# GpSimd adds the first chunk's products of two states ahead of TensorE's transposing add-up, and the side steps of all engines are placed anew

## The chip, the cores and the metric

One NeuronCore of a Trainium2 chip. The metric is the device time in microseconds of one execution; the median of three runs stands for a kernel. All data are fp32.

## The reference

A small vision tower over 64 images, each of 256 tokens of width 192. What matters here is the first block, a selective state-space layer with 384 channels and 32 states:

```
delta = softplus(xp[..., 64:])                     # [b, t, 384]
dA  = exp(delta[..., None] * A)                    # [b, t, 384, 32]
dBx = (delta * xc)[..., None] * Bm[:, :, None, :]
h   = dA_t * h + dBx_t                             # scan over the tokens t
y_t = einsum('bdn,bn->bd', h, C_t)                 # sum over the 32 states n
y   = y + xc * D;  y = y * silu(z);  return y @ Wout.T + residual
```

Ahead of it stand the gather of pixels, an embedding (3 to 192), a normalisation and a causal convolution of 7 taps. Behind it stand a ternary linear layer, a second, smaller state-space layer of which only a closed form of the states is needed, with a convolution of 4 taps, and a mixture of eight experts and a shared one, with normalisations between.

## The kernel before

A unit is two images, 512 tokens; there are 32 units. The state-space layer of a unit is the main loop: 32 states n times 3 chunks c of 128 channels are 96 slots (in the code a sub-step a = 3n + c), each over a tile of 128 channels x 512 tokens. In each slot:

- ScalarE makes `decay` = exp(delta * A) (L963) and a third of `sT`, delta * x * B with tokens on the partitions (L974).
- TensorE transposes a chunk of `sT` into the PSUM bank `D`, the fill: four matmuls (`fill`, L706). Two banks.
- VectorE scans along the tokens, `h` from `decay` and `D` (`scan`, L1338).
- GpSimd multiplies `h` of two slots at once, a block, with the replicated row of C (`weigh`, L1488, 128x1024). Blocks go through four buffers of `h`.
- TensorE transposes the product and adds it to the PSUM bank `y[c]`, the add-up: four matmuls with the identity (`add_up`, L721). The sum over the 32 states is made here. It stands four slots behind the scan.

When a unit's last slot is done VectorE takes y[c] over (`tail`). Everything else is a side step: the embedding, first convolution and projections of the unit ahead (with `delta`, `soft0` to `soft2`, `duT`), the second layer of the unit behind, and the experts of that unit and of the one behind it. In steady state all four compute engines and the DMA queue SP run a body of 96 slots, and each has its own table of side steps in `AT`. A number there modulo 96 is the slot and its quotient says how many units behind (negative: ahead) the unit is that it serves. Each engine's queue is in order, and a side step at slot j stands between the loop's own instructions of that slot; a step that waits holds what is behind it in its queue. For example, TensorE's body is, for each slot j: fill of j + 1, the side steps of j, add-up of j - 4. GpSimd's is `weigh` of the block of slots j - 2 and j - 1, for even j, then the side steps. Three PSUM banks T serve the side steps (`BANK`).

The waits of the loop: the fill of a waits until the scan of a - 2 is done; the scan waits for its fill and decay, and at a block's first slot for the add-ups of the block four before; `weigh` waits for the block's second scan and, every third block, for the DMA of C's rows (`c_rep`); an add-up at a block's first slot waits for `weigh`. `prenorm`, `norm0` to `norm4`, `bias`, `rstd` and `mul0` to `mul7` (an expert's hidden tile times its routing weights, which the DMA `crep` spreads over the partitions into one buffer) are GpSimd's side steps. `rstd` steps wait for VectorE's statistics (`mv`), `mul` for its `crep`. After the second convolution (`w_in` on TensorE, `tap1` and `gate1` on VectorE, `tanh1` on ScalarE) the states' closed form is a chain of small dependent operations between ScalarE and VectorE: `xd`, `xd_log`, `dt0` to `dt2`, `decay` (the step), `states0` to `states8`. The unit ahead has the chain `embed`, `norm0`, `x0T`, `xz`, `tap0`, `gate0`, `delta`, `exp`, `soft`, `duT`.

Of the kernel before, what the change touches and what calls it, by code (L numbers as in the profile page):

```python
# [15 lines left out]
ALU, ACT, AX = mybir.AluOpType, mybir.ActivationFunctionType, mybir.AxisListType  # L16
# [10 lines left out]
CI = DI // 128  # L27
# [6 lines left out]
SUM_BEHIND, TAIL_BEHIND = 4, 5  # L34
NH = 5
# [10 lines left out]
def columns(widths):  # L46

    at, start = {}, 0
    for name, w in widths:
# [69 lines left out]
}  # L119
BANK = {"actT0": 1, "actT1": 0, "actT2": 0, "outproj0": 1, "outproj1": 1, "x1T0": 0, "x1T1": 2, "ffn0": 1,  # L120
# [7 lines left out]
PLAN = {e: [[(name, a // SUBS) for name, a in at.items() if a % SUBS == j] for j in range(SUBS)] for e, at in AT.items()}  # L128

# [13 lines left out]
def build(nc, pixels, curve, p128, p96, fold, out, units=UNITS):  # L143
    ctx = ExitStack()
    with ctx:
# [156 lines left out]
        summed = Signal("summed", SUBS)  # L302
# [136 lines left out]
        def _(pe):  # L439
# [269 lines left out]
            def add_up(U, a):  # L709
# [8 lines left out]
                if s == 0:  # L718
                    pe.wait_ge(*weighted.of(U, b + 1))
# [285 lines left out]
        def _(dve):  # L1005
# [13 lines left out]
            def tail(V, c):  # L1019

                dve.wait_ge(*summed.of(V, SUBS - CI + c + 1))
                part = gz[:, V.parity, :, c * 128:(c + 1) * 128]
                v.tensor_tensor(part, y[c][:, :].rearrange("p (k d) -> p k d", k=TILES), part, ALU.mult).then_inc(gated.sem, 1)
# [308 lines left out]
            def scan(U, a):  # L1332
                b, s = a // NG, a % NG
                dve.wait_ge(*filled.of(U, a + 1))
                dve.wait_ge(*decay_ready.of(U, a + 1))
                if s == 0 and (b >= NX or U.has_previous):
                    dve.wait_ge(*summed.of(U, NG * (b + 1 - NX)))
                v.tensor_tensor_scan(h[:, b % NX, s, :], decay[:, a % NA, :], D[a % ND][:, :], 0.0, ALU.mult,  # L1338
                                     ALU.add).then_inc(scanned.sem, 1)
# [53 lines left out]
        def _(pool):  # L1393
# [88 lines left out]
            def weigh(U, b):  # L1482
# [5 lines left out]
                g_.tensor_tensor(h[:, b % NX], h[:, b % NX], row, ALU.mult).then_inc(weighted.sem, 1)  # L1488

# [96 lines left out]
```

## Time and profile before

| | |
|---|---|
| median of three runs | 6524.67 us (6522.2 to 6525.53) |
| profiled execution | 6527.77 us, span 6526.0 us |
| mean granted clock of TensorE | 0.975 |
| busy: TensorE, weight loads | 6115.6 us (94%), 4677.3 us (72%) |
| busy: VectorE, ScalarE, GpSimd | 5522.4 us (85%), 5546.2 us (85%), 4968.8 us (76%) |
| first scan, last scan | at 117.7 us and 6331.9 us |

Busy time is the union of an engine's instructions. Matmuls are pipelined, and those of a full stream are shown overlapping, so the distance from start to start is what one costs there. On VectorE and ScalarE too neighbours overlap by about 0.1 us. The windows of the rows below are cut at the starts of scans of units 15 to 17: unit 16's slot 0 starts at 3211.74 us, slot 48 at 3301.56, slot 56 at 3322.50, slot 64 at 3343.16, slot 80 at 3374.57, and unit 17's slot 0 at 3406.72; unit 15's slot 80 at 3179.59.

### The profile page before, as it was taken

The numbers are of one execution on the slowest core, as the hardware profiler recorded it, in microseconds if no ns is written. First come the engines' busy times: TensorE is split into PE (matmuls) and PEld (weight loads), VectorE is DVE, ScalarE is ACT, GpSimd is POOL, SyncE is SP. The second block draws the span as 40 slices with busy tenths as digits, with TensorE's granted clock in tenths as the row PEclk, the third lists the DMA queues.
The fourth block names the chain that finished last, engine by engine and source line by source line (L and its number), as shares of the span: only waits on it lengthen the run. The fifth ranks groups of instructions, "written<-read, shape, count | busy, mean of one in ns | idle before, by whom it ended". The sixth has DMA issues, their size and how long they took to land.

```text
span 6526.0 us, 104479 instructions
## 1 busy us (share of the span) xinstructions
PE 6115.6 (94%) x37468; PEld 4677.3 (72%) x37468; DVE 5522.4 (85%) x7864; ACT 5546.2 (85%) x9861; POOL 4968.8 (76%) x2790
## 2 busy tenths in 40 slices
PE   5899999999999999999999999999999999999986
PEld 3667777777777777777777777777777777777763
DVE  4888888888888888888888888888888888888873
ACT  4988898888898888898888898888898888888861
POOL 3777887777887777887777887777887777887772
PEclk8999999999999999999999999999999999999997
DMA  2111111111111111111111111111111111111110
GB/s 62 53 51 50 59 61 59 55 57 51 58 62 59 55 56 52 58 62 59 55 55 52 59 62 59 55 52 52 62 62 59 55 50 54 61 61 57 56 52 21
DMA packets 131265, 364.45 MB, mean 56 GB/s; under 512 B 14016, under 2 KB 30816, under 8 KB 130528
## 3 DMA queue, kind: packets, MB, share of 16 engines
q1 hardware_dynamic: 130656, 357.57, 16.2%
q8 instruction: 302, 4.95, 0.3%
q14 instruction: 211, 1.73, 0.1%
q0 software_dynamic: 96, 0.20, 0.0%
HBM read 342.31 MB, written 15.40 MB: 55 GB/s over the span
## 4 chain that ended last, share of the span: by engine, by line
PE 49%; ACT 21%; POOL 11%; DVE 10%; issue 6%; DMA 3%; DVEq 0%; POOLq 0%; SPq 0%; ACTq 0%
PE D L706 10%; PE y L721 10%; PE T L586 8%; ACT decay L963 6%; POOL h L1488 5%; ACT sT L974 5%; DVE h L1338 5%; PE T L658 4%; DMA crep<-cw_dram 3%; PE T L573 3%; PE T L616 2%; PE T L527 2%; PE T L628 2%; POOL hid L1458 2%; PE T L461 2%
## 5 line engine op out<-in xcount | busy, mean ns | idle before, releaser
L1338 DVE TENSOR_TENSOR_SCAN h<-decay,D 128x512 f32<-128x512 f32 x3072 | 3680.5, 1213 | 669.0 <-PE D L706 651.8
L1488 POOL TENSOR_TENSOR h<-h,c_rep 128x1024 f32<-128x1024 f32 x1536 | 3625.0, 2370 | 792.0 <-DVE h L1338 789.0
L963 ACT ACTIVATE decay<-delta,w 128x510 f32<-128x510 f32 x3072 | 2198.5, 716 | 376.5 <-DVE h L1338 355.4
L974 ACT ACTIVATE sT<-duT,Bt 128x384 f32<-128x384 f32 x4096 | 2375.5, 605 | 45.4 <-PE D L706 45.4
L721 PEld LDWEIGHTS y<-w,h 128*128 128x128 f32 x12288 | 1504.3, 142 | 748.1 <-issue 704.1
L706 PE MATMUL D<-w,sT 128*128 128x128 f32 x12288 | 1872.8, 275 | 126.9 <-DVE h L1338 92.3
L721 PE MATMUL y<-w,h 128*128 128x128 f32 x12288 | 1867.2, 274 | 7.1 <-POOL h L1488 6.2
L706 PEld LDWEIGHTS D<-w,sT 128*128 128x128 f32 x12288 | 1428.0, 142 | 201.3 <-DVE h L1338 125.7
L586 PE MATMUL T<-xeT,w 96*128 96x512 f32 x2304 | 1168.3, 602 | 10.6 <-DVE hid L1259 5.8
L586 PEld LDWEIGHTS T<-xeT,w 96*128 96x128 f32 x2304 | 375.3, 192 | 211.2 <-issue 187.0
L1458 POOL TENSOR_TENSOR hid<-hid,crep 128x512 f32<-128x512 f32 x256 | 326.4, 1275 | 189.9 <-DMA crep<-cw_dram 168.3
L573 PE MATMUL T<-w,hid 128*128 128x192 f32 x2304 | 435.4, 331 | 25.0 <-POOL hid L1458 24.7
L1283 DVE SCALAR_TENSOR_TENSOR T<-convin,w,T 128x512 f32<-128x512 f32 x576 | 426.5, 740 | 3.6 <-ACT T L873 2.0
L573 PEld LDWEIGHTS T<-w,hid 128*128 128x128 f32 x2304 | 374.8, 192 | 51.8 <-issue 26.8
L616 PE MATMUL T<-S,w 96*128 96x512 f32 x384 | 225.0, 685 | 71.9 <-ACT S L861 71.9
L658 PE MATMUL T<-xc,w 128*128 128x512 f32 x576 | 284.1, 604 | 6.5 <-DVE xc L1291 5.3
L1464 POOL TENSOR_TENSOR delta<-delta,S 128x512 f32<-128x512 f32 x96 | 122.9, 1280 | 187.4 <-DVE S L1307 187.4
L1407 POOL TENSOR_TENSOR rstd<-mv,w 128x4 f32<-128x4 f32 x128 | 26.0, 203 | 306.1 <-DVE mv L1015 306.1
L855 ACT ACTIVATE hid<-T 128x512 f32<-128x512 f32 x288 | 168.4, 585 | 102.4 <-PE T L573 53.6
L628 PE MATMUL T<-w,S 96*128 96x384 f32 x512 | 229.0, 577 | 8.6 <-DVE gz L1300 6.4
L1259 DVE SCALAR_TENSOR_TENSOR hid<-hid,T 128x512 f32<-128x512 f32 x288 | 192.7, 669 | 42.5 <-ACT hid L855 42.2
L1265 DVE TENSOR_TENSOR hid<-hid,T 128x512 f32<-128x512 f32 x288 | 192.4, 668 | 38.1 <-PE T L586 38.1
(176 smaller groups left out, 6416.3 us busy)
## 6 DMA issues: line engine op xcount, KB each, us to landing
c_rep<-c_dram SPq DMA_DIRECT2D x512, 512.0 KB, 3.6
crep<-cw_dram SPq DMA_DIRECT2D x256, 256.0 KB, 3.3
result<-xe SPq DMA_DIRECT2D x32, 384.0 KB, 2.5
w<-in_p SPq DMA_DIRECT2D x1, 2807.5 KB, 11.3
w<-in_p SPq DMA_DIRECT2D x1, 2745.0 KB, 23.2
c_dram<-rows SPq DMA_DIRECT2D x32, 64.0 KB, 1.6
tokc<-tok_dram SPq DMA_DIRECT2D x64, 3.0 KB
h<-in_fold SPq DMA_DIRECT2D x1, 672.0 KB, 23.5
```

Source lines behind the costliest of these rows:

```text
L573: last = mm(two(bank)[:, k % 2, :], hid[:, e % NH, tok(k)], w2[:, e, :], start=(e == ROUNDS[r][0]), stop=(e == ROUNDS[r][-1]))
L586: last = mm(T[bank][:, :], w[:, c, e * INTER:(e + 1) * INTER], xeT[:, c, :], start=(c == 0), stop=(c == KM - 1))
L628: last = mm(T[bank][:, 0:DI], x0T[:, c, tok(k)], win[:, c, DI:], start=(c == 0), stop=(c == KM - 1))
L658: last = mm(T[bank][:, :], wx_d[:, c, m * 128:(m + 1) * 128], xc[:, c, :], start=(c == 0), stop=(c == CI - 1))
L706: last = nc.tensor.transpose(D[a % ND][:, tok(k)], sT[:, n % NS, k, c * 128:(c + 1) * 128], ident)
L721: last = mm(y[c][:, tok(k)], h[:, b % NX, s, tok(k)], ident, start=False, stop=(n == DS - 1 and k == TILES - 1), is_transpose=True, skip_g ...
L963: f(halves(decay[:, a % NA, :])[:, :, 1:], halves(delta[:, U.parity, c, :])[:, :, 1:], ACT.Exp, scale=a_neg[:, c, n:n + 1]).then_inc(decay ...
L974: last = f(sT[:, n % NS, k, :], duT[:, U.parity, k, :], ACT.Copy, scale=Bt[:, U.parity, k, n:n + 1])
L1283: v.scalar_tensor_tensor(halves(T[bank][:, :]), convin0[:, :, t:t + L], cw0[:, m, t:t + 1], halves(T[bank][:, :]), ALU.mult, ALU.add).then ...
L1338: v.tensor_tensor_scan(h[:, b % NX, s, :], decay[:, a % NA, :], D[a % ND][:, :], 0.0, ALU.mult, ALU.add).then_inc(scanned.sem, 1)
L1458: g_.tensor_tensor(hid[:, e % NH, :], hid[:, e % NH, :], crep[:, :], ALU.mult).then_inc(expert_scaled.sem, 1)
L1488: g_.tensor_tensor(h[:, b % NX], h[:, b % NX], row, ALU.mult).then_inc(weighted.sem, 1)
```

## The change

For chunk 0 (`PRE = (0,)`) the add-up of an even state (the first of a pair, slots 0, 6, 12, ...) is left out. GpSimd adds that state's product to the next state's product (slots 3, 9, 15, ...) right after the multiplication of the block that holds the latter, and TensorE's add-up of the latter carries both. Per unit 16 add-ups of 96 go and 16 additions of 128x512 come. Their count is kept by a new semaphore, `paired`; the scan that reuses the first one's buffer waits for it.

```diff
+PRE = (0,)
...
+def first_of_pair(a):
+    return a % CI in PRE and a // CI % 2 == 0
+def second_of_pair(a):
+    return a % CI in PRE and a // CI % 2 == 1
...
-        summed = Signal("summed", SUBS)
+        paired = Signal("paired", joins(SUBS))
+        summed = Signal("summed", sums(SUBS))
...
                     last.then_inc(diag_in.sem, 1)
-                if s == 0:
+                if first_of_pair(a):
+                    return
+                if second_of_pair(a):
+                    pe.wait_ge(*paired.of(U, joins(a + 1)))
+                elif s == 0 or first_of_pair(a - 1):
                     pe.wait_ge(*weighted.of(U, b + 1))
...
                 if s == 0 and (b >= NX or U.has_previous):
-                    dve.wait_ge(*summed.of(U, NG * (b + 1 - NX)))
+                    dve.wait_ge(*summed.of(U, sums(NG * (b + 1 - NX))))
+                    for k in range(NG * (b - NX), NG * (b + 1 - NX)):
+                        if first_of_pair(k):
+                            dve.wait_ge(*paired.of(U, joins(k + CI + 1)))
...
                 g_.tensor_tensor(h[:, b % NX], h[:, b % NX], row, ALU.mult).then_inc(weighted.sem, 1)
+                for s in range(NG):
+                    a = NG * b + s
+                    if second_of_pair(a):
+                        mine, other = h[:, b % NX, s, :], h[:, (a - CI) // NG % NX, (a - CI) % NG, :]
+                        pool.wait_ge(*weighted.of(U, b + 1))
+                        g_.tensor_tensor(mine, mine, other, ALU.add).then_inc(paired.sem, 1)
```

(`sums(a)` and `joins(a)` count the add-ups and the additions up to slot a.)

The tables `AT` and `BANK` are replaced. Most steps move by a few slots. The steps that move far, or that the text below speaks of, by slot (the number of `AT` modulo 96), before and after:

| engine | step: slot before, slot after |
|---|---|
| TensorE | up4a 93, 1; w_in0a 39, 45; w_in1a 41, 47; w_in2a/b 43/44, 48/49; down10a/b and down11a/b 46, 50/51; xda/b/c 47/47/48, 52/54/54; down13a/b 49, 57; x0T0/1 50, 58/59; xz0a 52, 61; w_outs1 60, 65; xz1a 60, 68; embed1 21, 33; delta2a/b/c 78/78/79, 79/80/80; cwT 89, 92; duT2 90, 89 |
| ScalarE | w_in0/1/2 41/43/45, 47/48/50; tanh1_0/1/2 43/46/47, 49/52/53; xd, xd_log, decay 49, 55/56/58; embed1 21, 38; x0T0/1 50, 58/59; soft 80, 82; cwT 89, 93 |
| VectorE | tap1_00 to gate1_2 42 to 47, 48 to 54; res410 48, 57; dt0 to dt2 50, 58; states0 to states8 51 to 56, 60 to 63; tap0_00 to tap0_25 57 to 70, 63 to 74; route5 to route8 77 to 79, 81 to 83; soft0/1/2 82/83/87, 84/84/84; route16 86, 86 |
| GpSimd | mul0 to mul4 0/4/6/9/10, 1/5/8/11/14; mul5/6/7 28/39/45, 42/46/49; rstd0 19, 20; norm1 20, 24; rstd1 33, 37; prenorm 35, 38; rstd_pre 27, 42; norm0 47, 53; norm2 48, 57; bias 50, 59; rstd4, norm4 51/53, 64; rstd3, norm3 60/61, 66; soft0/1/2 83/83/86, 84/85/86 |
| SP | crep0 0, 94 (of the unit before); crep5/6/7 16/30/35, 44/46/50; img 5, 14; rows 83, 81; cw 93, 92; store 53, 62 |

In the new table TensorE's two thirds of `delta2` and VectorE's `route5` to `route8` are at or behind slot 80. One line of each kind as it stands in the diff:

```diff
-           "soft1": -13, "soft2": -10},
+           "norm2": 153, "bias": 155, "rstd4": 256, "norm4": 256, "rstd3": 162, "norm3": 162, "soft0": -12,
+           "soft1": -11, "soft2": -10},
```

## Rows read from the trace of the kernel before

**Rows 1.** Windows: us of the window, each engine's busy us (instructions), clock, DMA

```profile
3179.59:3301.56 121.97, 121.74 (x784) 95.20 (x783) 104.77 (x138) 109.32 (x191) 103.97 (x61) 1.00 0.18 62
...
3301.56:3374.57 73.01, 66.09 (x390) 49.29 (x389) 67.26 (x110) 63.80 (x119) 51.21 (x28) 0.98 0.15 50
...
3211.74:3406.72 194.98, 187.83 (x1172) 144.49 (x1171) 172.03 (x246) 173.12 (x308) 155.17 (x87) 0.99 0.17 57
```

**Rows 2.** Window of slots 56 to 63 of unit 16

```profile
3322.50:3343.16 20.66, 18.22 (x118) 14.97 (x119) 20.19 (x33) 16.15 (x30) 14.07 (x9) 1.00 0.13 42
```

**Rows 3.** Who waited for whom, whole span: us, times, longest

```profile
POOL h L1488 <- DVE h L1338: 789.0, 594, 10.6
...
DVE h L1338 <- PE D L706: 651.8, 865, 14.4
...
POOL rstd L1407 <- DVE mv L1015: 306.1, 96, 18.5
...
POOL hid L1458 <- DMA crep<-cw_dram: 168.3, 102, 34.9
```

**Rows 4.** Timeline of TensorE around slot 46: start, us, what, count

```profile
3293.11 1.02 PE L504 MATMUL T<-xT,w 96*128 96x512 f32 x2
...
3293.97 0.60 PE L721 MATMUL y<-w,h 128*128 128x128 f32 x4
...
3294.41 0.60 PE L706 MATMUL D<-w,sT 128*128 128x128 f32 x4
...
3295.72 2.77 PE L573 MATMUL T<-w,hid 128*128 128x192 f32 x16
...
3298.32 0.60 PE L721 MATMUL y<-w,h 128*128 128x128 f32 x4
```

**Rows 5.** Groups by line and form: count, busy us, mean ns, idle before

```profile
L1078 DVE SCALAR_TENSOR_TENSOR T<-small,w,T 128x512 f32<-128x512 f32 x288 | 213.6, 742 | 5.3 <-ACT T L800 3.9
...
L1085 DVE SCALAR_TENSOR_TENSOR act<-T,act 128x512 f32<-128x512 f32 x96 | 65.3, 680 | 2.1 <-ACT T L810 1.2
...
L809 ACT ACTIVATE act<-T 128x512 f32<-128x512 f32 x96 | 56.8, 592 | 20.3 <-DVE T L1078 20.3
...
L1419 POOL TENSOR_TENSOR S<-S,rstd 128x768 f32<-128x768 f32 x32 | 46.9, 1467 | 2.5
```

**Rows 6.** Timeline of GpSimd, one soft step

```profile
3381.40 1.27 POOL L1464 TENSOR_TENSOR delta<-delta,S 128x512 f32<-128x512 f32 x1 [1.43 <-DVE S L1307]
...
3382.75 1.27 POOL L1467 TENSOR_TENSOR S<-delta,xc 128x512 f32<-128x512 f32 x1
```

**Rows 7.** Timeline of VectorE and GpSimd at the start, the soft steps

```profile
100.31 2.96 DVE L1307 SCALAR_TENSOR_TENSOR S<-S 128x512 f32<-128x512 f32 x3 [16.86 <-ACT S L933]
...
101.08 1.64 POOL L1464 TENSOR_TENSOR delta<-delta,S 128x512 f32<-128x512 f32 x1 [51.99 <-DVE S L1307]
```

**Rows 8.** What TensorE's add-ups (L721) waited for

```profile
  POOL h L1488: 29.4, 89
```

**Rows 9.** Timelines of VectorE, GpSimd and TensorE around one block

```profile
3231.78 1.22 DVE L1338 TENSOR_TENSOR_SCAN h<-decay,D 128x512 f32<-128x512 f32 x1 [0.39 <-PE D L706]
...
3233.79 1.28 POOL L1458 TENSOR_TENSOR hid<-hid,crep 128x512 f32<-128x512 f32 x1 [0.85 <-DMA crep<-cw_dram]
...
3235.02 7.04 POOL L1488 TENSOR_TENSOR h<-h,c_rep 128x1024 f32<-128x1024 f32 x3
...
3237.68 0.60 PE L721 MATMUL y<-w,h 128*128 128x128 f32 x4
```

**Rows 10.** GpSimd's multiplications (L1488): min/median/max ns, and one of them

```profile
L1488 POOL TENSOR_TENSOR h<-h,c_rep x1536: 2348/2370/2411, 120.1 to 6333.2; 128x1024 f32<-128x1024 f32 x192
...
3290.06 2.38 POOL L1488 TENSOR_TENSOR h<-h,c_rep 128x1024 f32<-128x1024 f32 x1 [1.54 <-DVE h L1338]
```

**Rows 11.** The drain, a window after the last scan

```profile
6331.90:6526.00 194.10, 127.39 (x424) 79.74 (x422) 57.95 (x136) 29.13 (x52) 48.59 (x43) 0.78 0.08 25
```

**Rows 12.** A window near slot 53 of another unit

```profile
1156.00:1165.00 9.00, 7.54 (x19) 4.54 (x20) 6.67 (x10) 6.89 (x13) 8.03 (x5) 0.62 0.13 44
```

More of the change, by code:

```diff
@@ L69, with count, sums, joins @@
 AT = {
[49 rows of a table removed]
-}
-BANK = {"actT0": 1, "actT1": 0, "actT2": 0, "outproj0": 1, "outproj1": 1, "x1T0": 0, "x1T1": 2, "ffn0": 1,
[6 rows of a table removed]
[50 rows of a table added]
+}
+BANK = {"actT0": 1, "actT1": 2, "actT2": 0, "outproj0": 2, "outproj1": 2, "x1T0": 0, "x1T1": 1, "ffn0": 1,
[6 rows of a table added]
         "down10": 1, "down11": 0}
 PLAN = {e: [[(name, a // SUBS) for name, a in at.items() if a % SUBS == j] for j in range(SUBS)] for e, at in AT.items()}
+def first_of_pair(a):
+    return a % CI in PRE and a // CI % 2 == 0
+def second_of_pair(a):
+    return a % CI in PRE and a // CI % 2 == 1
+def count(which, a):
+    per_unit = sum(which(k) for k in range(SUBS))
+    return sum(which(k) for k in range(a % SUBS)) + a // SUBS * per_unit
+def sums(a):
+    return a - count(first_of_pair, a)
+def joins(a):
+    return count(second_of_pair, a)
 class Unit:
@@ L1019, in tail @@
             def tail(V, c):
-                dve.wait_ge(*summed.of(V, SUBS - CI + c + 1))
+                dve.wait_ge(*summed.of(V, sums(SUBS - CI + c + 1)))
                 part = gz[:, V.parity, :, c * 128:(c + 1) * 128]
```

108 rows, old and new, of tables (AT, BANK) are left out of this document.

## The prediction, made before the changed kernel was run

> **What bounds the kernel now.** I read the page first: TensorE is busy for 94% of the span, ScalarE and VectorE for 85% each, GpSimd for 76%, and the chain that ended last runs over all four, so no engine alone sets the end. Then I cut one unit of the steady loop out of the trace (unit 16, from its first scan to the next unit's first scan) and split the loop in two at places where the balance turns. The long stretch, slots 80 to 47 of the next unit (64 slots), takes 122.0 us, and TensorE is busy for 121.7 of them: it is the bound there, with GpSimd at 104.0. The short stretch, slots 48 to 79 (32 slots), takes 73.0 us; TensorE is busy for 66.1 only, VectorE for 67.3, and none is full [rows 1]. In its slots 56 to 63 TensorE is idle for 2.4 us of 20.7 while VectorE is busy for 20.2 [rows 2]. So the kernel is TensorE-bound for two thirds of a unit and bound by VectorE and by the small dependent operations for one third. The waits say the same from the other side: GpSimd waits 789 us for scans, VectorE 652 us for fills [rows 3].
>
> **What is removed.** An add-up of one state and chunk is four matmuls. In a full TensorE stream it takes 0.44 us from its start to the next group's start (3293.97 to 3294.41), not the 0.60 us it is shown busy [rows 4]. Sixteen of 96 per unit go: 16 x 0.44 = 7.0 us a unit, 4.7 of them in the long stretch and 2.3 in the short one. Over 32 units that is 225 us, the most that the removal itself can give.
>
> **What is added.** Sixteen GpSimd additions per unit of 128x512 by 128x512. The trace has that form: 1.27 us, and 1.35 us from start to start when the second waits for the first (3381.40 to 3382.75) [rows 6]. The addition waits for its block's multiplication in the same way, so 1.35 x 16 = 21.6 us a unit, 14.4 in the long stretch and 7.2 in the short one. GpSimd goes from 155.2 [rows 1] to 176.8 us a unit. TensorE's own demand in start-to-start terms is less than its busy time; with 187.8 busy less 7.0 the two are near each other, and GpSimd is no longer the engine with room.
>
> **What is moved.** Reading the old against the new slots, these cross the border between my stretches. TensorE: w_in2, down10, down11 and two thirds of xd go from the long to the short stretch, 8 matmuls of 512 columns at 0.43 us (0.86 us for two) and 16 of 192 at 0.16 (2.60 us for 16) [rows 4] = 6.0 us; two thirds of delta2 go back, 4 of the first kind, 1.7 us; net 4.3. VectorE: nine tap1 and three gate1, 9 x 0.74 + 3 x 0.68 = 8.7 us [rows 5], against route5 to route8 going back (about 2.0 us by estimate, small operations); less some 0.09 us of overlap for each of 8 more instructions, net 6.0. ScalarE: w_in1, w_in2 and the three tanh1, ten operations of the size of the one at 0.59 us, by estimate up to 0.7 for those with a factor and a bias, 6.3 us [rows 5], less ten overlaps, 5.3. GpSimd: mul7 (1.28 [rows 9]) and norm0, two operations of 1.47 [rows 5], 4.2 us. On SP the store, crep5 to crep7 and img move with their users; the write of the routing weights (cw) now stands ahead of the next unit's first c_rep transfer, in slot 92 instead of behind it in 93. Two GpSimd slots separate that transfer from its use, so I count nothing, and if it were late it would cost a wait of 1 to 2 us a unit, inside the bounds below.
>
> **The long stretch after.** TensorE 121.7 - 4.3 - 4.7 = 112.7 us. GpSimd 104.0 - 4.2 + 14.4 = 114.2 us. So GpSimd passes TensorE here. It can be late for a while: between the end of a block's second scan and TensorE's first use of the block there is a room that varies. In the tightest place I found the scan ended at 3233.0, the multiplication (delayed by an expert's one that waited for its DMA) ran 3235.0 to 3237.4, TensorE took it at 3237.68: a room of 2.3 us beside the 2.4 us multiplication [rows 9]. In a loose place the multiplication starts at 3290.06 and TensorE's use at 3298.32 [rows 4, 10], 5.9 us after its end. Today all waits of add-ups for GpSimd are 29 us in 89 times over the whole span [rows 8]. With a lateness of up to some 5 us carried into the short stretch, where GpSimd has time, the floor is TensorE's 112.7 and the 0.3 us that it idles today, 113.0; without any, and with GpSimd's own idle time behind VectorE and the crep DMAs kept (306 us and 168 us over the span, 15 us a unit, of which perhaps half stays) [rows 3], it is 114.2 + 7 = 121. I take 116, nearer the floor because those waits shrink by themselves when GpSimd comes late to them: -6.0 us, bounds -9.0 and -1.
>
> **The short stretch after.** TensorE 66.1 + 4.3 - 2.3 = 68.1, VectorE 67.3 + 6.0 = 73.3, ScalarE 63.8 + 5.3 = 69.1, GpSimd 51.2 + 4.2 + 7.2 = 62.6. VectorE alone fills the old 73.0. If all its idle time (5.7 us) goes, the stretch takes 73.3 (+0.3); if all stays, 79.0 (+6.0). The chain of state operations (dt, decay, states0 to states8) and the embedding's chain (x0T, xz, tap0) are squeezed into slots 55 to 75, which keeps some of that idle time. I take 77, +4.0.
>
> **The three soft operations.** VectorE's soft0 to soft2 stood apart and now stand in one slot, so the second and third run while GpSimd works on the first. The trace shows that pairing once, at the start: three of them took 2.96 us instead of 3 x 0.68, and GpSimd's addition 1.64 instead of 1.27 [rows 7]. That is +1.0 us on VectorE and +0.4 on GpSimd per unit, in a place where VectorE has room: I count +0.3, bounds 0 and +1.1. The Trainium skill (GPSIMD Engine Reference, 1. Specifications) says GpSimd shares its SBUF interfaces with VectorE and contends with VectorE instructions that have two SBUF inputs; the startup rows agree. The scans, with one operand in PSUM, are not of that kind, and GpSimd's multiplications beside them keep to 2348 to 2411 ns [rows 10].
>
> **Sum.** -6.0 + 4.0 + 0.3 = -1.7 us a unit. The time to the first scan, unit 0 with its lighter side work, and the drain after the last scan (194.1 us, TensorE busy for 127.4) [rows 11] have the same dependences as before; I count 0 for them, within 10 us. Thirty-one units give -53 us. The profiled execution took 6527.8 us (span 6526.0), so 6475; it lay 3 us above the median of the runs, so about 6471.
>
> **Rivals.**
> 1. TensorE's gain comes whole: GpSimd's lateness is always covered and the short stretch keeps its time. -9.0 + 1.5 = -7.5 us a unit, 6292 us. For it: TensorE's long full stretch and the few waits for GpSimd. Against it: VectorE's 73.3 us. Chance 0.2.
> 2. The other side: GpSimd becomes the bound of the long stretch. From the point where its lateness passes the room of some 5 us, the add-ups wait, with them fills and scans, since all stand in order in TensorE's queue. The long stretch then takes 120.5 (-1.5), the short one 77 (+4.0): +2.5 us a unit, 6602 us. For it: 114.2 against 112.7, and the tight places; behind the soft steps (slots 84 to 86) 7.7 us of GpSimd work come in a row. Against: the loose places. Chance 0.33.
> 3. The two changes cancel: -6 and +6, 6525 us. Chance 0.1.
> 4. The clock. Once a unit, near slot 53, the granted clock falls to 0.62 on average over 9 us [rows 12], that is, part of the time at 1.2 instead of 2.4 GHz, after TensorE's idle time there. With less work for TensorE the low stretch may last longer. At up to 2 us a unit (9 us at 0.62 holds 3.4 us of lost work, half of it hidden) it turns 6471 into 6530. The Trainium skill (TensorE: Matmul & The Clock Gate, What's actually happening) has the same two levels and an idle TensorE as the reason for the lower. Chance 0.05, inside the others.
>
> **Numbers.** The forecast case has 0.32, rival 1 0.2, rival 2 0.33, rival 3 with the clock 0.15. A measurement tells 0.2% (13 us) from no change. Faster: 0.53; within 0.2%: 0.1; slower: 0.37. The outer bounds are 6240 and 6710; eight in ten lie between 6330 and 6610. The forecast case alone spans 6400 to 6510.
>
> **What would show it.** Right: 512 GpSimd additions at 1.27 us; TensorE about 7 us a unit less; the long stretch near 116, the short one near 77 us; the waits of GpSimd for scans cut from 789 to under 350 us. Wrong: waits of add-ups for GpSimd of more than 100 us (rival 2), or a short stretch under 74 us (rival 1), or the first one still at TensorE's full load.

## The result, and the profile after

The changed kernel takes 6425.34 us (median of four runs, 6422.56 to 6430.04) against 6523.43 us for the kernel before in the same measurement: ratio 0.9852, 95% interval 0.9835 to 0.9869. The forecast was 6470 us, the range 6330 to 6610. The direction was right; the gain forecast, 53 us, was about half of the 98 us that came.

Where the time went, from the starts of the scans. The first scan starts at 114.4 us instead of 117.7 (-3.3). Unit 0 takes 169.8 instead of 154.9 (+14.9). The 31 units after it take 192.1 us on average instead of 195.5 (-102.8 together). The drain takes 187.6 instead of 194.1 (-6.5). The profiled span is 6428.2 us.

First the windows of unit 16 of the changed kernel, cut as in [rows 1] at its own scans: the long stretch (unit 15's slot 80 to slot 48), the short one (slots 48 to 79) and the unit. Columns as in [rows 1]: TensorE, its weight loads, VectorE, ScalarE, GpSimd, clock, DMA share, GB/s.

```profile
3140.14:3253.55 113.41, 111.45 (x711) 85.64 (x710) 98.86 (x134) 102.89 (x181) 109.86 (x65) 1.00 0.20 65
3253.55:3333.18 79.63, 70.85 (x398) 51.90 (x397) 73.34 (x114) 69.74 (x129) 65.43 (x39) 0.98 0.15 50
3171.65:3364.68 193.03, 182.30 (x1108) 137.53 (x1107) 172.20 (x246) 172.62 (x309) 175.29 (x104) 0.99 0.18 58
```

The long stretch fell from 122.0 to 113.4 us, the short one rose from 73.0 to 79.6. In the long stretch GpSimd is now busy for 109.9 us (97%) and nearly fills it, where TensorE did before.

The page's chain that ended last of the changed kernel, its shares by engine and by line:

```profile
POOL 50%; ACT 15%; DVE 13%; PE 10%; issue 8%; DMA 3%; POOLq 0%; DVEq 0%; SPq 0%; ACTq 0%
POOL h L1524 31%; DVE h L1374 5%; POOL h L1530 5%; POOL hid L1494 5%; ACT sT L1007 4%; ACT decay L996 4%; DVE T L1316 3%; PE D L735 2%; DMA crep<-cw_dram 2%; POOL S L1503 2%; POOL delta L1500 2%; PE y L754 1%; PE T L602 1%; PE T L615 1%; PE T L687 1%
```

In the kernel before, the shares by engine were:

```profile
PE 49%; ACT 21%; POOL 11%; DVE 10%; issue 6%; DMA 3%; DVEq 0%; POOLq 0%; SPq 0%; ACTq 0%
```

TensorE had 49% of that chain and has 10%; GpSimd had 11% and has 50%. The additions (L1530), by the page's groups (count, busy us, mean ns, idle before); then what the multiplications (L1524) waited for, to set beside [rows 3]; then two rows of what the add-ups (L754) waited for, to set beside [rows 8]:

```profile
L1530 POOL TENSOR_TENSOR h<-h 128x512 f32<-128x512 f32 x512 | 652.6, 1275 | 40.2
...
  DVE h L1374: 373.1, 177
...
  POOL h L1524: 282.5, 541
  POOL h L1530: 13.7, 47
```

512 additions of 1.275 us, with 0.08 us ahead of each for the multiplication's end, as priced. GpSimd waits 373 us for scans instead of 789 (the prediction had asked for under 350). TensorE waits 296 us for GpSimd at add-ups instead of 29.

GpSimd in a dense part of the long stretch, slots 32 to 47 of unit 16 (timeline: start, us, what, count, in brackets idle time if there was any):

```profile
3225.49 7.01 POOL L1524 TENSOR_TENSOR h<-h,c_rep 128x1024 f32<-128x1024 f32 x3
3232.58 1.27 POOL L1530 TENSOR_TENSOR h<-h 128x512 f32<-128x512 f32 x1
3233.81 2.37 POOL L1524 TENSOR_TENSOR h<-h,c_rep 128x1024 f32<-128x1024 f32 x1
...
3240.30 1.46 POOL L1475 TENSOR_TENSOR xs<-xs,mv 128x768 f32<-128x768 f32 x1
3241.85 1.47 POOL L1477 TENSOR_TENSOR act<-xs,rstd 128x768 f32<-128x768 f32 x1
...
3250.55 1.28 POOL L1494 TENSOR_TENSOR hid<-hid,crep 128x512 f32<-128x512 f32 x1
```

No row of this timeline, those left out here included, has an idle time noted: GpSimd runs with no gap but the 0.08 us ahead of a dependent operation.

### The profile page after: what moved, and what is told of

It is laid out like the page before. It is cut to its first block, busy times and chain, and to the rows that moved or that the text cites. A ratio compares the mean times of both kernels' runs of the same rounds, so it can differ in the third digit from the quotient of the medians.

```text
span 6428.2 us, 101406 instructions
## 1 busy us (share of the span) xinstructions
PE 5921.3 (92%) x35420; PEld 4452.6 (69%) x35420; DVE 5528.8 (86%) x7864; ACT 5530.3 (86%) x9861; POOL 5615.3 (87%) x3302
## 4 chain that ended last, share of the span: by engine, by line
POOL 50%; ACT 15%; DVE 13%; PE 10%; issue 8%; DMA 3%; POOLq 0%; DVEq 0%; SPq 0%; ACTq 0%
POOL h L1524 31%; DVE h L1374 5%; POOL h L1530 5%; POOL hid L1494 5%; ACT sT L1007 4%; ACT decay L996 4%; DVE T L1316 3%; PE D L735 2%; DMA crep<-cw_dram 2%; POOL S L1503 2%; POOL delta L1500 2%; PE y L754 1%; PE T L602 1%; PE T L615 1%; PE T L687 1%
## 5 line engine op out<-in xcount | busy, mean ns | idle before, releaser
L1524 POOL TENSOR_TENSOR h<-h,c_rep 128x1024 f32<-128x1024 f32 x1536 | 3617.7, 2368 | 373.1 <-DVE h L1374 373.1
L754 PEld LDWEIGHTS y<-w,h 128*128 128x128 f32 x10240 | 1249.3, 143 | 738.8 <-issue 506.8
L735 PEld LDWEIGHTS D<-w,sT 128*128 128x128 f32 x12288 | 1447.4, 143 | 348.7 <-ACT sT L1007 204.1
L754 PE MATMUL y<-w,h 128*128 128x128 f32 x10240 | 1580.5, 277 | 89.3 <-POOL h L1524 83.6
L1530 POOL TENSOR_TENSOR h<-h 128x512 f32<-128x512 f32 x512 | 652.6, 1275 | 40.2
L657 PE MATMUL T<-w,S 96*128 96x384 f32 x512 | 195.7, 506 | 24.5 <-ACT S L894 16.5
L1111 DVE SCALAR_TENSOR_TENSOR T<-small,w,T 128x512 f32<-128x512 f32 x288 | 210.0, 740 | 3.7 <-ACT T L833 2.5
```

The lines of the kernel that those rows point to most:

```text
L735: last = nc.tensor.transpose(D[a % ND][:, tok(k)], sT[:, n % NS, k, c * 128:(c + 1) * 128], ident)
L754: last = mm(y[c][:, tok(k)], h[:, b % NX, s, tok(k)], ident, start=False, stop=(n == DS - 1 and k == TILES - 1), is_transpose=True, skip_g ...
L1530: g_.tensor_tensor(mine, mine, other, ALU.add).then_inc(paired.sem, 1)
```

## The experiments

Each run was timed beside the kernel before, which took between 6519 and 6523 us in these measurements; the changed kernel was timed in the first of them only, so that differences of a few us between runs of different measurements are not sure. The stretches are means over units 4 to 27, from the starts of the scans; "pairs" is the number of pairs per unit whose first add-up is left out.

| run | tables | pairs | us | ratio to before, interval | long | short | unit 0 |
|---|---|---|---|---|---|---|---|
| before | old | 0 | 6523 | 1 | 122.3 | 73.8 | 154.9 |
| changed | new | 16 | 6425 | 0.9852 (0.9835 to 0.9869) | 113.5 | 79.3 | 169.8 |
| tables only | new | 0 | 6467 | 0.9919 (0.9903 to 0.9936) | 114.2 | 80.4 | 161.5 |
| pairs only | old | 16 | 6743 | 1.0343 (1.0321 to 1.0366) | 130.2 | 73.5 | 163.6 |
| narrow additions | new | 16 | 6364 | 0.9762 (0.9745 to 0.9778) | 111.3 | 79.9 | 161.7 |
| all add-ups | new | 16 | 6489 | 0.9956 (0.9939 to 0.9972) | 115.2 | 79.6 | 166.5 |
| old tables, 12 pairs | old | 12 | 6533 | 1.0016 (1.0007 to 1.0026) | 123.3 | 72.9 | 160.6 |
| 13 pairs | new | 13 | 6431 | 0.9859 (0.9843 to 0.9875) | 114.1 | 78.8 | 161.4 |
| late pairs | new | 8 | 6420 | 0.9841 (0.9825 to 0.9857) | 114.3 | 78.5 | 161.2 |
| early pairs | new | 8 | 6455 | 0.9898 (0.9882 to 0.9915) | 113.2 | 80.7 | 163.3 |
| two chunks, late | new | 12 | 6554 | 1.0049 (1.0032 to 1.0065) | 118.7 | 78.1 | 167.5 |
| narrow taps | new | 16 | 6384 | 0.9793 (0.9777 to 0.9809) | 113.5 | 77.9 | 160.2 |
| narrow tanh | new | 16 | 6428 | 0.9853 (0.9837 to 0.9869) | 113.5 | 79.5 | 170.1 |

### The tables without the pairs

```diff
-PRE = (0,)
+PRE = ()
```

> The changed kernel with its new tables of side steps but without the pairing: TensorE does all 96 add-ups, GpSimd adds nothing. Theory A (the additions and the tables work together; GpSimd is now the bound of slots 80 to 47): TensorE gets its 4.7 us back in the long stretch and bounds it again at about 117 us, the short stretch stays at 78 to 79, a unit takes 195 to 197 us, 6490 to 6560 us in all. Theory B (the gain comes from the new placement alone): about 6425 us. Theory C (the new tables, made for another balance, cost by themselves): over 6580 us.

Measured 6467 us, between theories A and B: the new placement gives by itself 0.81% of the 1.48%. By it the long stretch is 8.1 us shorter and the short one 6.6 longer. The windows of unit 16, long and short:

```profile
3153.97:3268.71 114.74, 114.29 (x755) 90.91 (x753) 98.53 (x134) 103.38 (x182) 99.85 (x56) 1.00 0.20 64
3268.71:3348.07 79.36, 71.37 (x418) 53.02 (x417) 73.37 (x113) 69.80 (x129) 55.78 (x32) 1.00 0.15 48
```

TensorE is shown busy for nearly the whole long stretch here, 114.7 us in this unit; I had it at 117. To see what moved, each matmul can be counted by its distance to the next in a full stream (for each form, the 20th percentile of those distances) instead of by its shown busy time. So counted, TensorE's work in the long stretch was 118.4 us before, not 121.7, and is 111.4 with the new tables (106.6 in the changed kernel): the placement moved some 7 us of it, not 4.3. The count of matmuls by form in unit 16's long stretch says which: beside the steps of the prediction, three more matmuls of 512 columns of `w_in` left it, one of `delta2` fewer came back, and one add-up and half a fill left it too. These steps stand in slots next to the border, and TensorE executes them a little ahead of or behind the scan by which the stretch is cut.

### The pairs on the old tables

The whole change but for the tables: `AT` and `BANK` stay those of the kernel before.

```diff
+PRE = (0,)
```

> The kernel before with the pairing alone, on its old tables. Theory A: GpSimd's 14.4 us more in the long stretch stand beside the norms and expert steps that the old tables put there; it goes to 118 us busy plus waits of its own, so the long stretch stays at 118 to 124 us against 122.3 before and the short one at 73 to 76: a unit of 192 to 199 us, 6400 to 6610 us, with the add-ups' waits for GpSimd far over 29 us. Theory B' (the pairing is enough, the tables only follow it): 6425 us or less. Theory C' (the old tables can't carry it): over 6600 us.

Measured 6743 us, 3.4% slower, beyond theory A's range and within C': 7.9 us a unit come in the long stretch, although GpSimd is busy for 116.9 of its 128.1 us there and TensorE's work is 4.8 us less (figures of unit 16, which is one of the shorter units; the mean is 130.2). Scan by scan the loss lies in slots 12 to 15 (+5.3 us) and 38 and 39 (+4.0 us). TensorE's timeline there, unit 16 (in brackets: idle time before, and what ended it):

```profile
3352.04 0.66 PE L753 MATMUL y<-w,h 128*128 128x128 f32 x4 [1.57 <-POOL h L1523]
...
3354.62 2.29 PE L601 MATMUL T<-w,hid 128*128 128x192 f32 x6 [1.48 <-POOL hid L1493]
...
3400.46 0.61 PE L483 MATMUL T<-w,act 128*96 128x128 f32 x4 [3.32 <-POOL act L1476]
```

The transpose xnT0 (L483) stands in slot 37 of the old table and waits 3.3 us for prenorm, which GpSimd brings late because additions now stand in its queue ahead of it; behind xnT0 stand the fills and with them all scans. The waits of xnT0 for prenorm were 9.3 us over the whole span in the kernel before and are 104.2 us here. An expert's down projection (L601) and an add-up (L753) wait for GpSimd in slots 12 to 15 in the same way. Add-ups that wait for an addition itself stand idle for 13.3 us only, over the whole span; those that wait for a multiplication, late behind additions and expert steps, for 206.6 us. So the additions cost mainly by other work that GpSimd then brings late.

Behind these waits the clock takes a part. The granted clock never left its upper level in the long stretch of units 4 to 27 of the kernel before; here it is at the lower one, 1.2 GHz, for 8.0 us a unit, in slots 13 to 16 and 38 to 39, behind TensorE's idle time. Slots 38 and 39 of two units, one in which the clock stayed up and one in which it fell (columns as in [rows 1]):

```profile
3397.47:3405.02 7.55, 4.56 (x29) 3.51 (x30) 3.02 (x4) 4.33 (x8) 7.47 (x5) 1.00 0.00 0
3600.55:3609.67 9.12, 6.13 (x29) 4.87 (x30) 3.02 (x4) 5.47 (x10) 9.04 (x6) 0.81 0.00 0
```

Before, these two slots took 4.5 us. The late prenorm costs 3.1 us, and the clock 1.6 more in the units where it falls, 1.0 on average. In slots 12 to 15 every unit has the lower clock, so that its part of the 5.3 us can't be read apart.

### The old tables without four of the additions

Against the run before:

```diff
-    return a % CI in PRE and a // CI % 2 == 0
+    return a % CI in PRE and a // CI % 2 == 0 and a % SUBS // (2 * CI) in PAIRED
+PAIRED = (2, 3, 6, 7, 8, 9, 10, 11, 12, 13, 14, 15)
```

> The old tables with twelve of the sixteen pairs: those of slots 0, 6, 24 and 30 keep their two add-ups, because in the run with all pairs on the old tables the loss of 7.9 us a unit in the long stretch lies in slots 12 to 15 and 38 to 39, where TensorE waits for an expert step and for the prenorm that GpSimd brings late. Theory L (late side steps at two places make the loss, not GpSimd's load as such): without the four additions ahead of them most of the 7.9 us goes, the long stretch falls from 130.2 to 119 to 124 us and the whole to 6450 to 6560 us. Rival (GpSimd's load as such): a quarter of the additions less brings a quarter of the loss back, 128 us, about 6680 us.

Measured 6533 us, and the long stretch fell from 130.2 to 123.3: a quarter of the additions made seven eighths of the loss. Theory L's range holds. The clock stays up in the long stretch here, so a part of what came back is the clock's. The four pairs left out are all in the long stretch, where GpSimd is fullest; a run without four others of that stretch, which would tell the two places from the stretch's load, was not made. With twelve pairs the old tables are still not faster than with none (1.0016), though 5.2 us a unit of add-ups are gone.

### The additions' load and the add-ups' load

```diff
-g_.tensor_tensor(mine, mine, other, ALU.add)
+g_.tensor_tensor(mine[:, 0:1], mine[:, 0:1], other[:, 0:1], ALU.add)
```

> The changed kernel with GpSimd's additions cut to 1 of 512 columns, so that an addition takes about 0.15 us instead of 1.27: it leaves out nearly all of chunk 0's even states. All waits and TensorE's work stay. Theory A (GpSimd bounds the long stretch): its 12 us less there let the stretch fall to TensorE's 109 to 110 us, and the short one by 0 to 2; a unit of 187 to 189 us, 6250 to 6310 us. Rival (TensorE or the scans bound everywhere, GpSimd is only busy): 6400 to 6425 us.

Measured 6364 us, between the two theories: -61 us. The long stretch goes from 113.5 to 111.3, not to 109 or 110; the short one stays. An addition took 0.19 us, so some 17 us a unit of GpSimd's work are worth only 1.6 us a unit, and another 8 us in unit 0. GpSimd, full for 97% of the long stretch, holds it back, but by 2.2 us only; behind it TensorE is shown busy for 110.8 of 111.3 us. Counted from start to start its work is 106.6 us, so what keeps the stretch above that is not shown. The long stretch of unit 16:

```profile
3106.66:3217.96 111.30, 110.81 (x711) 85.90 (x710) 98.33 (x134) 102.64 (x181) 100.22 (x66) 1.00 0.20 67
```

In the counterpart TensorE does all add-ups again while GpSimd keeps the additions:

```diff
-                if first_of_pair(a):
-                    return
...
-    return a - count(first_of_pair, a)
+    return a
```

> The changed kernel in which TensorE does all 96 add-ups although GpSimd also adds the pairs (the even states of chunk 0 are summed twice): TensorE's 7.0 us a unit come back, GpSimd's load stays. Theory A: in the long stretch GpSimd is the bound and TensorE fits below it, so it costs 1 to 3 us a unit, 6455 to 6520 us. Rival (TensorE is still the bound): 7 us a unit, about 6640 us.

Measured 6489 us, +63 us or 2.0 us a unit for 7.0 us of TensorE work: theory A's range. Four runs on the new tables now make a square, with and without the additions, with and without the add-ups. Without the additions' load, leaving the add-ups out is worth 102 us (6467 to 6364); with it, 63 (6489 to 6425). The additions cost 22 us beside all add-ups (6467 to 6489) and 61 us without them (6364 to 6425). On either way the pairing gives 41 us in sum. So the two prices can't be told apart: some 40 us are gained only where TensorE and GpSimd are relieved together, which fits two engines that are nearly full at once. The clock has a part in these prices: in the short stretch it is low for 5.0 us a unit with the tables alone, 6.7 with the narrow additions, 3.4 in the changed kernel and 1.6 with all add-ups, and within one run the units with more of it have a short stretch longer by up to 1.5 us. TensorE's 225 us of add-ups are worth less than half of that even when the additions cost next to nothing.

### Which pairs pay

Sets of pairs by their number (slots 6p to 6p + 3), with the edit shown above on the new tables: all but 4, 5 and 6; 8 to 15; 0 to 7.

> The changed kernel without the pairs of slots 24, 30 and 36, where the slots took 0.3 to 0.6 us more with the full additions than with additions of one column. Theory L: GpSimd's lateness there costs more than TensorE's 1.3 us of add-ups save, so this is equal or faster by up to 0.8 us a unit, 6400 to 6430 us. Rival (each pair helps alike, 6466 to 6425 us for sixteen): 6433 us.

> The changed kernel with the eight pairs of slots 48 to 95 alone. Against the tables alone (6466) the sixteen pairs gave 1.1 us a unit in the short stretch and 0.7 in the long one. Theory L: the late half is where GpSimd has room (65 to 90% busy), so it keeps most of the gain, 6420 to 6440 us. Rival (it is TensorE's load that counts, and it binds in the early half): 6445 to 6460 us.

> The changed kernel with the eight pairs of slots 0 to 47 alone, the counterpart of the late half. Theory L: GpSimd is full there, the gain is small, 6450 to 6475 us. Rival: TensorE binds there, 6430 to 6445 us.

Measured 6431, 6420 and 6455 us. Thirteen pairs are no faster than sixteen; 6431 lies between theory L's 6430 and the rival's 6433, and the run can't tell them apart. For the halves theory L holds: the eight late pairs give all of the gain. The eight early ones give 11 us, a quarter of it, with an interval that overlaps that of the tables alone. The late pairs' gain stands wholly in the short stretch (80.4 to 78.5; the long one stays at 114.3), where no engine is full by its shown busy time. Why some 2.2 us of add-ups less are worth 1.9 there is not shown. In steady state the late pairs equal all sixteen (192.8 us a unit both); they are ahead by unit 0, 161.2 against 169.8 us. 6420 and 6425 us have overlapping intervals, so a gain over the changed kernel is not shown.

Four more pairs in chunk 1, where GpSimd has most room:

```diff
-PRE = (0,)
+PRE = {0: range(8, 16), 1: range(11, 15)}
-    return a % CI in PRE and a // CI % 2 == 0
+    return a % SUBS // (2 * CI) in PRE.get(a % CI, ()) and a // CI % 2 == 0
```

> The changed kernel with the eight pairs of chunk 0 in slots 48 to 95, as in the run of the late pairs (6420 us), and four more pairs of chunk 1 in slots 67 to 88, where GpSimd is least busy. Theory L (an addition pays where GpSimd has room): 1.7 us of add-ups less in slots 64 to 95 bring 0.3 to 1.0 us a unit, 6388 to 6412 us. Rival (TensorE no longer binds there, or GpSimd's three soft steps at slots 84 to 86 come late): 6420 us or more.

Measured 6554 us: theory L missed and its rival, which had named the soft steps, holds. The stretch of slots 88 to 95 takes 17.6 us instead of 13.4. One row of what the scans waited for shows why; with the late pairs alone it had 1.3 us in 2 waits:

```profile
  POOL h L1530: 141.9, 33
```

A pair of chunk 1 spans three blocks instead of two, so its first buffer of `h` stays taken for longer. Behind the soft steps of slots 84 to 86 GpSimd's addition comes late, and the scan that wants the buffer waits up to 5 us. Here too the clock adds to it: in most units it falls to 1.2 GHz behind this wait. The units in which it stays up take 15.9 to 16.3 us for slots 88 to 95, those in which it is low the longest 18.4 to 18.6, so of the 4.1 us some 1.4 are the clock's. What these pairs lacked was not room in GpSimd's share of the stretch but time until the next user of the buffer.

### What bounds the short stretch

```diff
-v.scalar_tensor_tensor(halves(T[bank][:, :]), convin0[:, :, t:t + L], ...
+part = halves(T[bank][:, :])[:, :, 0:16]
+v.scalar_tensor_tensor(part, convin0[:, :, t:t + 16], ...
```

> The changed kernel with the 18 operations of the first convolution on VectorE (slots 63 to 74) cut to 32 of 512 columns: it leaves out most of that convolution. VectorE loses about 9 us of its 73 in the short stretch, nothing else changes. Theory V (VectorE bounds the short stretch since the change): the stretch falls from 79.3 to 72 to 75 us, 6290 to 6370 us in all. Rival (the stretch is set by ScalarE and the order of small dependent steps): 77 us or more, over 6360 us.

Measured 6384 us; theory V fell. VectorE is busy for 65.1 instead of 73.3 us and the short stretch fell by 1.4 us only. (The profiled execution, at 6376 us, is the fastest of its four; of the 54 us by which it is shorter than the changed kernel's, 13 lie in unit 0 and the head.) The short stretch of unit 16:

```profile
3221.32:3298.95 77.63, 70.44 (x398) 52.41 (x397) 65.09 (x113) 69.15 (x129) 65.43 (x39) 0.98 0.15 50
```

Then ScalarE, cutting `tanh1`'s two operations to 32 columns (`act1[:, m, 0:32]`, `T[bank][:, 0:32]`):

> The changed kernel with ScalarE's six operations behind the second convolution (the copy and the tanh of tanh1_0 to tanh1_2, slots 49 to 53) cut to 32 of 512 columns: it leaves out most of that activation. ScalarE loses 2.7 us of the 17.8 and 21.1 that it is busy in slots 48 to 55 (18.4 us) and 56 to 63 (21.3 us). Theory S (ScalarE, not VectorE, bounds slots 48 to 63): these sixteen slots fall by 1.8 to 2.7 us, 6340 to 6370 us in all. Rival (GpSimd, at 17.3 and 20.2 us there, or the order of small dependent steps): under 1 us, 6395 to 6425 us.

Measured 6428 us: no effect, as the rival has it. The changed kernel's chain of waits suggests why, in order of time (start, us, what), at slots 50 to 59:

```profile
3257.82 1.25 POOL hid L1494
...
3259.09 3.05 DMA crep<-cw_dram
...
3262.28 1.27 POOL hid L1494
...
3263.69 2.19 PE T L602 x12
...
3275.40 1.28 ACT L860
...
3277.09 1.28 ACT L996
```

First an expert's chain sets the pace: mul6, the DMA of the next `crep` into the one buffer, mul7, the down projection that waits for it in TensorE's queue. Two of the three tanh steps lie beside it, and the third follows at 3267.4. From 3266.8 to 3281.3 ScalarE then works without a stop, with two table loads of 1.28 us among the steps of the second layer (the last two rows). This part of the chain was read, not tested. What can be said is that neither VectorE's load nor these ScalarE operations set the short stretch, and GpSimd's additions don't either: the narrow additions took 7.4 us of GpSimd's work off it, and it stayed at 79.9 us. By the chain it changes hands several times.

## Why the prediction was right, and where its steps missed

**What bounds the kernel.** Right in kind: TensorE in two thirds of a unit, no single engine in the rest. I took 121.7 us of shown busy time as TensorE's work where a full stream needs 118.4, so the engine was fuller on paper than in fact. The Trainium skill (Trainium Kernel Development and Optimization, Performance Expectations) calls matmul busy time a bad metric because matmuls are pipelined; the rows agree, in which four matmuls of an add-up are shown busy for 0.60 us and cost 0.44 [rows 4].

**The whole.** 45 us lie between the forecast and the measurement. In steady state -3.4 us a unit came where I had -1.7: the long stretch gave 2.9 us more than forecast, and the short one took 1.5 more, so that the second miss hid half of the first.

**The prices.** Right: 0.44 us an add-up group, 512 additions of 1.275 us. GpSimd's unit went to 175.3 us, 176.8 forecast.

**The long stretch**, -6.0 forecast, -8.9 measured, just inside the bounds (-9.0 to -1). Three terms were mis-sized. The moves carried some 7 us of TensorE's work out of it, not 4.3, because steps near the border execute on its other side. GpSimd is busy for 109.9 us there, not 114.2: it comes late to the short stretch and does there what I had counted here (65.4 us, not 62.6). And its own waits, half of which I had kept at 7 us, went almost entirely: it is idle for 3.5 us of 113.4. That GpSimd passes TensorE here and holds the stretch back was right. One sign was the wrong one: I had named more than 100 us of the add-ups' waits for GpSimd as the mark of rival 2, they came to 296 us, and rival 2's time did not come. TensorE, with 106.6 us of work in 113.5, can afford these waits.

**The short stretch**, +4.0 forecast, +5.5 measured, within +0.3 to +6.0. VectorE is busy for 73.3 us, exactly the sum forecast, but it is not what sets the stretch, as the narrow taps show. The reasoning by one engine's share was wrong there, and that the number fell within the bounds was luck.

**The soft steps.** Right in kind: VectorE's three went from a mean of 694 to 1046 ns, 1.1 us a unit (1.0 forecast), and GpSimd's six from 1280 to about 1396 ns, 0.7 us (0.4 forecast). What this costs in time, 0.3 us in the sum, no run shows by itself. These are the rows by form after:

```profile
L1340 DVE SCALAR_TENSOR_TENSOR S<-S 128x512 f32<-128x512 f32 x96 | 95.1, 1046 | 14.6 <-ACT S L966 14.6
...
L1500 POOL TENSOR_TENSOR delta<-delta,S 128x512 f32<-128x512 f32 x96 | 134.7, 1403 | 98.4 <-DVE S L1340 98.4
L1503 POOL TENSOR_TENSOR S<-delta,xc 128x512 f32<-128x512 f32 x96 | 133.5, 1390 | 7.5
```

**Head, unit 0 and drain**, 0 within 10 us forecast; -3.3, +14.9 and -6.5, +5.1 in sum. The sum held, the parts did not. Of unit 0's 14.9 us, 6.6 come with the new tables alone. The other 8.3 come with the sixteen pairs: unit 0 is about 8 us shorter with no pair, with thirteen, with the eight late ones and with the narrow additions, 9.6 with the narrow taps, but only 6.5 with the eight early pairs, 3.3 with all add-ups and 2.3 with the pairs of two chunks. Which wait makes these 8 us stays open.

**The rivals.** Rival 1 (the whole gain) and rival 3 (none) did not come. Rival 2's mechanism came, a full GpSimd, without its price. Where it comes with its price is the old tables: there one late prenorm in TensorE's queue costs 3.1 us a unit, as much as nearly the whole gain of the changed kernel. Rival 4 (the clock) did not come in the changed kernel: the clock is low for 3.4 us a unit instead of 5.7, still in the short stretch only, and the mean granted clock is 0.979 instead of 0.975. It came on the old tables, and in the long stretch, where I had not looked for it.

## What to carry to other kernels

Work moved from a full engine to an idle one pays less than its length: here 7.0 us a unit of TensorE's were worth 3.4 us with the additions next to nothing, and the full additions took 1.6 back. What decides is who waits behind the engine that takes the work on. Ask for each of its other steps how much later it now comes and which in-order queue stands behind that step; the same sixteen additions cost 3.4% or gave 0.6%, by where the side steps stood. Where TensorE then waits, look at its granted clock too: on the old tables and with the pairs of two chunks a stretch at half clock stood behind the wait. Add up the prices of two nearly full engines only together, since relief of one alone gave less. And weigh load by stretch in distances from start to start, not in shown busy time.

## What the runs showed of the hardware

VectorE's soft operation, whose inputs are both in SBUF, and the two GpSimd operations of the soft step slow each other when they run at the same time. Of VectorE's three in a unit the last runs wholly beside GpSimd's and takes up to 1.77 us instead of 0.69; GpSimd's first two take up to 1.66 and 1.62 us instead of 1.27, in the steady loop as at the start. The Trainium skill (GPSIMD Engine Reference, 8. Key points) has this contention; the rows by form above agree. GpSimd's multiplications beside the scans, which have one input in PSUM, stayed at 2337 to 2412 ns even with GpSimd at 97%.

With the pairs on the old tables TensorE's granted clock fell from 2.4 to 1.2 GHz behind idle time in a stretch that was full before. The same wait did not always do it: at slot 38 it fell behind 3.33 us of idle time in unit 17 and stayed up behind 3.32 us in unit 16. Slots 38 and 39 took 9.12 us in the one and 7.55 in the other.
